# ScalarE's clamp of the experts' rows ahead of its copy of the heads, and the read-back of those rows with tiles 6 and 7 in front

### What is the reference?

```python
xn = _layernorm(x, axis=-1)                         # x: (2, 512, 512)
x = x + attention(xn, wq, wk, wv, wo) + experts(xn, W_gate, b_gate, W_e, b_e)

def attention(x, wq, wk, wv, wo):
    ...
    s = jnp.where(mask, einsum(q, k) * scale, -inf) # j <= i and i - j < 64
    o = einsum(softmax(s), v)
    return o @ wo.T

def experts(x, W_gate, b_gate, W_e, b_e):
    logits = x @ W_gate + b_gate
    _, top_idx = jax.lax.top_k(logits, 2)
    y_all = jax.nn.relu(jnp.einsum('bsd,edh->bseh', x, W_e) + b_e)
    y = jnp.take_along_axis(y_all, top_idx[..., None], axis=2)
    return y.mean(axis=2)
```

### What does the change do?

ScalarE's clamp now stands ahead of its copy of the heads in steps 2, 4 and 7, where it stood behind. The read-back of `y_rows` is issued in the order 6, 7, 0, 1, 2, 3, 4, 5 (`SUM_FIRST` is `[6, 7]`); the additions and the stores keep their order.

```diff
             sp.wait_ge(y_added, 16 * (NZ + MT))
             sp.wait_ge(w_split, split_count(G - 1, "e1b", True))
-            for t in range(T):
+            for t in SUM_FIRST + [t for t in range(T) if t not in SUM_FIRST]:
                 sp.dma_start(y_in[:, t, :], y_rows[t * P:(t + 1) * P, :]).then_inc(x_in[t], 16)
...
                     if s not in X_EARLY:
                         rows_hi(g, s, last)
+                    if tile_at(Y_STEP, s, last) is not None:
+
+                        c = Y_STEP[s]
+                        act.wait_ge(y_bias, tile(g, c) + 1)
+                        act.wait_ge(y_added, 16 * NZ + g * (16 * MP) + 16 * c)
+                        nc.scalar.activation(y[:, :], p_y[:, :], ACT.Relu, scale=0.5).then_inc(y_relu, 1)
                     if 1 <= s <= T:
                         act.wait_ge(o_mm, unit(g, s))
                         nc.scalar.copy(oT[0][:, :, :].rearrange("p h (c q) -> p c h q", c=4),
                                        p_o[:, :].rearrange("p (c h q) -> p c h q", c=4, h=HG)).then_inc(o_hi, 1)
-                    if tile_at(Y_STEP, s, last) is not None:
-
-                        c = Y_STEP[s]
-                        act.wait_ge(y_bias, tile(g, c) + 1)
-                        act.wait_ge(y_added, 16 * NZ + g * (16 * MP) + 16 * c)
-                        nc.scalar.activation(y[:, :], p_y[:, :], ACT.Relu, scale=0.5).then_inc(y_relu, 1)
                     if s in (2, 4) and tile_at(Y_STEP, {2: 4, 4: 7}[s], last) is not None:
```

More of the change, by code:

```diff
@@ L667, in a_pass @@
                         rows_hi(g, s, last)
[L668 to L671, removed]
                     if tile_at(Y_STEP, s, last) is not None:
@@ L677, in a_pass @@
                         nc.scalar.activation(y[:, :], p_y[:, :], ACT.Relu, scale=0.5).then_inc(y_relu, 1)
+                    if 1 <= s <= T:
+                        act.wait_ge(o_mm, unit(g, s))
+                        nc.scalar.copy(oT[0][:, :, :].rearrange("p h (c q) -> p c h q", c=4),
+                                       p_o[:, :].rearrange("p (c h q) -> p c h q", c=4, h=HG)).then_inc(o_hi, 1)
                     if s in (2, 4) and tile_at(Y_STEP, {2: 4, 4: 7}[s], last) is not None:
```

### What does the profiler show before the change?

One profiled execution on the slowest core, in us unless ns is written; L12 is line 12 of the kernel. 1 busy time (PEld: TensorE's weight loads), 2 busy tenths in 40 slices (PEclk: granted clock), 3 DMA queues, 4 the chain that ended last, 5 costly groups with the idle time before them and its releaser, 6 DMA issues.

```text
span 683.7 us, 11366 instructions
## 1 busy us (share of the span) xinstructions
PE 664.6 (97%) x3586; PEld 569.8 (83%) x3586; DVE 395.8 (58%) x769; ACT 341.3 (50%) x893; POOL 304.4 (45%) x282
## 2 busy tenths in 40 slices
PE   7999999999999999999999999999999999999995
PEld 7788888888888888878888888878888888878884
DVE  5647267644776267644765367634775376635773
ACT  3241267534764276535664267526664367426551
POOL 4082155622581256522680257423671248324415
PEclk9999999999999999999999999999999999999998
DMA  8676855426370546327360636327350637236133
GB/s 290 210 271 260 232 178 162 112 46 222 109 199 1 137 166 187 85 46 243 97 190 0 167 136 200 73 65 238 108 165 2 186 120 219 48 83 221 32 112 150
DMA packets 64865, 98.56 MB, mean 144 GB/s; under 512 B 5840, under 2 KB 36560, under 8 KB 64848
## 3 DMA queue, kind: packets, MB, share of 16 engines
q1 hardware_dynamic: 59072, 83.92, 38.5%
q0 software_dynamic: 5776, 14.42, 10.1%
HBM read 77.09 MB, written 21.23 MB: 144 GB/s over the span
## 4 chain that ended last, share of the span: by engine, by line
PE 88%; issue 4%; DVE 3%; POOL 2%; DMA 1%; ACT 1%; SPq 0%; POOLq 0%; DVEq 0%; ACTq 0%
PE p_item L986 36%; PE p_out L1168 15%; PE p_y L986 9%; PE p_out L1172 8%; PE p_o L986 5%; PE p_scores L1127 5%; PE p_pt L1140 4%; PE p_scores L1129 2%; PE p_y L1153 1%; POOL acc L535 1%; PE p_item L1039 1%; DMA v_rows<-qT_lo 1%; DVE ring L955 1%; PE p_scores L1061 1%; POOL w_e_lo L428 0%
## 5 line engine op out<-in xcount | busy, mean ns | idle before, releaser
L428 POOL TENSOR_TENSOR w_e_lo<-stage,w_e_hi 128x1024 fp32r<-128x1024 f32 x47 | 120.4, 2764 | 108.8 <-ACT w_e_hi L553 108.8
L657 ACT ACTIVATE ring<-ring,nmax 128x96 f32<-128x96 f32 x256 | 93.0, 369 | 27.9 <-DVE nmax L933 27.9
L986 PE MATMUL p_item<-xT_hi,w_q_hi 128*128 128x512 f32 x256 | 103.5, 404 | 0.0
L1168 PE MATMUL p_out<-w_o_hi,oT_hi 128*128 128x512 f32 x256 | 102.4, 400 | 0.8 <-ACT oT_hi L670 0.8
L1168 PE MATMUL p_out<-w_o_lo,oT_hi 128*128 128x512 f32 x256 | 100.2, 391 | 0.0
L986 PE MATMUL p_item<-xT_hi,w_q_lo 128*128 128x512 f32 x256 | 100.1, 391 | 0.0
L986 PE MATMUL p_item<-xT_lo,w_q_hi 128*128 128x512 f32 x256 | 100.0, 391 | 0.0
L434 POOL TENSOR_TENSOR carry<-iota_e 128x1 f32<-128x1 f32 x69 | 21.3, 309 | 173.8 <-ACT y L677 163.4
L670 ACT CAST oT_hi<-p_o 128x512 fp32r<-128x512 f32 x64 | 37.5, 586 | 115.4 <-PE p_o L986 115.4
L711 DVE TENSOR_TENSOR qT_lo<-p_item,qT_hi 128x512 fp32r<-128x512 f32 x64 | 44.0, 690 | 71.0 <-ACT qT_hi L563 71.0
L884 DVE TENSOR_TENSOR acc<-p_out,acc 128x512 f32<-128x512 f32 x64 | 44.1, 688 | 55.9 <-PE p_out L1172 55.9
(11 more groups left out here) (175 smaller groups left out, 1499.8 us busy)
## 6 DMA issues: line engine op xcount, KB each, us to landing
stage<-in_we SPq DMA_DIRECT2D x46, 512.0 KB, 4.1
stage<-in_wq SPq DMA_DIRECT2D x16, 512.0 KB, 4.5
v<-v_rows SPq DMA_DIRECT2D x32, 256.0 KB, 3.3
stage<-in_wo SPq DMA_DIRECT2D x16, 512.0 KB, 7.4
be_b<-in_be SPq DMA_DIRECT2D x23, 256.0 KB, 4.0
v_rows<-qT_hi SPq DMA_DIRECT2D x16, 256.0 KB, 2.7
v_rows<-qT_lo SPq DMA_DIRECT2D x16, 256.0 KB, 3.5
v<-v_rows SPq DMA_DIRECT2D x32, 128.0 KB, 3.4
```

Of the source, the lines that this page charges most:

```text
L428: nc.gpsimd.tensor_tensor(lo_ap, staged(name), F(hi_ap), ALU.subtract).then_inc(w_split, 1)
L657: e = nc.scalar.activation(pr[:, s % 2, c, :], pr[:, s % 2, c, :], ACT.Exp, bias=nmax[:, s % 2, c:c + 1], scale=1.0, accum_out=rsum[:, s % ...
L986: ins = nc.tensor.matmul(out_ap, a, b, start=(n == 1), stop=(n == 3 * len(terms)))
L1168: nc.tensor.matmul(p_out[:, :], oT[0][:, h, :], w_o[n][:, h, :], start=(h + n == 0), stop=False)
```

### What were the times without the change?

| what | value |
|---|---|
| time, median of 3 runs | 686.05 us (681.87 to 687.36) |
| profiled execution: its time, its span | 685.63 us, 683.7 us |
| mean granted TensorE clock | 0.995 |
| PE (TensorE matmul) busy | 664.6 us, 97% |
| DVE (VectorE) busy | 395.8 us, 58% |
| ACT (ScalarE) busy | 341.3 us, 50% |
| POOL (GpSimd) busy | 304.4 us, 45% |

### What happened to the run time?

The edit hardly moved the run time (-0.39%).

The kernel after took 682.14 us (median of 22 runs, 678.91 to 684.2) beside 684.93 us of the kernel before (22 runs, 681.68 to 687.36): ratio 0.9961, 95% interval 0.9949 to 0.9974. Its profiled execution has a span of 681.6 us, against 683.7 us.

What follows compares the result with a forecast made beforehand. TensorE, 97% busy, bounds the passes; only the end gives. Sums start 4.7 us sooner (1.9 clamp, 2.8 order), but 2.3 us count, as VectorE's last addition then sets the end: 686.05 - 2.3 = 683.7 us, range 680.4 to 686.6.

Steps and rivals of the forecast that it cites:

- nothing is to be had inside the passes: Inside the passes: TensorE is busy for 97% of the span, so moving the clamp there gains next to nothing.
- the sums wait for tile 6's load: At the end: GpSimd's sums begin with tile 6, whose load is issued seventh, about 2.8 us behind the first.
- the end passes to VectorE's last addition: At the end: the sums end at about 674.7 or before, so VectorE's addition at 677.86 sets the end.
- the sums start 4.7 us or more sooner: At the end: the clamp ahead of the copy brings about 1.9 us, tile 6's load issued first at least 2.8.
- the second term: Read-back order at the end: tile 6's load, issued first instead of seventh, lands at least about 2.8 us sooner.
- tiles 6 and 7 queue behind tile 5's sum: Stores at the end: issued in order, so finished tiles wait; last store by 680.75, 2.9 us behind the last addition.
- The size, 2.3 us: At the end: the last store is issued by about 678.4 instead of 680.75, so 2.3 of 4.7 us count.
- step 7's copy starts 1.9 us later: Step 7: copy starts at 298.3 instead of 296.4, TensorE wants it at 303.10; absorbed, otherwise 13.3 us over seven passes.

### Why was the prediction right, and where its chain was wrong?

The forecast was 683.7 us, 2.3 us faster than the 686.05 us known then; measured were 682.14 us, at a ratio of 0.9961 (0.9949 to 0.9974), 2.7 us of 684.93.

The main cause: before, the program ended when GpSimd had finished. The DRAIN record that closes its queue ended 4.1 us behind the last of its eight sums, and these sums started late because the load of tile 6, the first that they need, was issued seventh. With that load in front, and the clamp ahead of the copy, the sums end at 673.31 instead of 679.42 us, the drain at 677.4 instead of 683.5, and the end passes to the store of tile 7 behind VectorE's last addition. Against that addition the sums end 7.4 us sooner, but only 3.4 us of it count: from the end of the addition to the end of the span there were 5.84 us before and 2.44 us after.

That the drain set the end is shown from both sides. Six idle sums more on GpSimd, for which no store waits, put the kernel after back to 684.73 us (ratio 1.0007, 0.9981 to 1.0033): all stores were in at 679.8, but the drain ended at 682.7 and the span at 683.0. And with tiles 6 and 7 stored as soon as their own sums and additions were done, ahead of tile 5, the kernel before gained nothing (1.0003, 0.9989 to 1.0017): its stores were in 2.8 us behind the last sum instead of 3.4, but the drain ended 1.2 us later than that.

- That nothing is to be had inside the passes, as TensorE is busy for 97%: right. The two halves of a pass take 27.12 and 48.98 us with either place of the clamp; single passes were longer where an expert's weights came late, in kernels with either place.
- That the sums wait for tile 6's load, and that the end passes to VectorE's last addition: right. With the read-back order alone the span already ended 2.5 us behind that addition, and the kernel came to a ratio of 0.9965 (0.9948 to 0.9983); the clamp's place alone gave 0.9973 (0.9958 to 0.9987), both 0.9961.
- That the sums start 4.7 us or more sooner, 1.9 from the clamp and 2.8 from the order: the lower bound held, but the second term was far too small. Against the last addition the read-back is issued 1.64 us sooner (19.15 us ahead of its end instead of 17.51). The first sum follows the first issue by 2.62 instead of 9.13 us, a gain of 6.5 us (5.4 to 6.5 us between any two traces of the two orders). Of the wait of 9.13 us only 2.8 us were the place in the order of issue; that the rest is the data of the six loads in front is likely, and was not tried. The extra microseconds were worth nothing, as the end had passed to VectorE's addition.
- That tiles 6 and 7 queue behind tile 5's sum and that their stores set the end: wrong. This is the step that failed. The stores were in at 682.8, but GpSimd's drain lasted until 683.5. The forecast came out all the same because both hang on the last sum: the stores were in 3.4 us behind it and the drain was over 4.1 us behind it, so that earlier sums pull either one forward. That the two lie only 0.7 us apart is luck. The Trainium skill (VectorE: DVE Perf Modes, section "The DRAIN you can't avoid") gives about 12 ns, constant, on all five engines for the DRAINs that the runtime puts ahead of and behind a kernel. The records read here are put down to the kernel's own block, and that figure does not serve for them: the sync engine's took 13 ns, GpSimd's 12.87 us before.
- The size, 2.3 us: a little small. The end was taken to follow the last store's issue by about 3 us in both kernels; before it did, by 3.3 us, but through the drain. After, the single store issued at 679.23 is in at 681.3 and the span ends at 681.6, 2.4 us behind the issue. That 0.9 us and a last issue 2.5 us sooner against the addition make the 3.4 us between the two tails. The spans of these two executions differ by only 2.1 us, as the one after spent 1.6 us more in the passes (three had late weights) and 0.3 us less ahead of them. The tail of 5.84 us is itself on the high side: in the two kernels that differ from the one before in the order and the waits of the stores alone, the first sum came 8.5 and 8.2 us behind the first load's issue instead of 9.1, and the span ended 5.3 and 5.1 us behind the addition. By these traces the change takes 2.6 to 3.4 us off the end, and the 2.8 us between the medians lie in that.
- That step 7's copy starts 1.9 us later and that this is absorbed: right. It starts 1.8 us later against TensorE's use and ends 4.3 us ahead of it. With four clamps more ahead of it the ratio stayed at 0.996 (0.9944 to 0.9975); with twelve more TensorE waited 3.25 us for it and the kernel took 716.05 us. A kernel with the new read-back that has the clamp ahead of the copy in the last pass alone came out 0.2% above the kernel after measured beside it. Their passes take the same time in the traces, and the 1.5 us between the two profiled executions lie ahead of the passes; whether the medians differ for that reason is left open.

Are the ends of GpSimd's rows to be trusted for this? The Trainium skill (Perfetto Trace Analysis, section "GPSIMD Engine Instruction") warns that spans of GpSimd's instructions are unreliable. Here they can be checked: the store that waits for the last sum was issued at 679.45, right behind the end of 679.42 that the row gives.

### What carries over to other kernels?

Before the end of a program is put down to the last store, look at what each engine still has to finish: work on GpSimd that no store waits for can set the end, as its drain ended 4.1 us behind its last sum here. Let a consumer's first tile be the first one loaded: the tile that was loaded seventh of eight could be used 5.4 to 6.5 us sooner when it was loaded first. Gains on two feeders of one chain don't add up once another chain sets the end.

### What did the runs show of the hardware that was not expected?

GpSimd's drain ended 4.0 to 4.1 us behind its last sum in all fourteen traces (among them 683.5 behind 679.42, 677.4 behind 673.31, 680.8 behind 676.76, 682.7 behind 678.64). What it does in that time was not tried.

A wait of TensorE can cost more than itself. In the kernel with twelve clamps more, a wait of 3.25 us was followed by a mean granted clock of 0.60 over 2.6 us and of 0.78 over 3 us, stretches in which part of the time goes at 1.2 and part at 2.4 GHz. The half of that pass grew by 5.1 us. In two of the seven passes the clock stayed at 1.00 behind a wait of 3.22 us, and the half grew by 3.5 us; in the first pass it was at 0.50, the lower level, for 5.6 us, and the half grew by 6.2 us. What decides between these was not tried.
